# A four-layer graph network: layer 1's messages in PSUM, and one-hot shares on ScalarE in two sums

### What does this kernel compute?

```python
# layer 1, per edge (src, dst are the edge's two nodes)
gate = silu(edge_attr @ W1.T + b1) @ W2.T + b2
gate = gate + sum(emb[z[src]] * (emb[z[dst]] @ adaptW.T), -1)
msg  = gate * h[dst] * (cw * node_mult[dst])[:, None]
agg  = segment_sum(msg, src); tot = segment_sum(node_mult[dst], src)
# layer 2: out[dst] += (x @ W)[src] * dinv[src] * dinv[dst], and the loops
# layer 3: for each of 4 relations r: out_r[dst'] += h[src'] * where(relation == r, w, 0)
```

### What was edited?

In layer 1's edges the message is built in a PSUM tile of three banks, one for each sub-batch, in place of SBUF tiles for gate and message; the split in three parts is made for each sub-batch of 8 edges rather than once for all 24. The MLP's transposes and first stage have one PSUM bank each instead of two. In layer 2's sum VectorE makes the one-hots of 6 of 8 columns and ScalarE those of 2 (as Relu(1 - |code - iota|)), with four buffers instead of two. In layer 3's sum VectorE makes 7 and ScalarE 1.

```diff
@@ layer1_edges
-        message = sb("message", [P, B, H + 1])
+        (tp,), (hp,), gp_ps = ps("tp", 1), ps("hp", 1), ps("gp", 2)
+        banks = ctx.enter_context(nc.psum_tensor("e1message", [P, KB, 512], F32))
+        wide = banks[:, :, 0:SB * (H + 1)].rearrange("p k (b f) -> p k b f", f=H + 1)
...
-                    pe.wait_ge(turned_back, u + 1)
+                    pe.wait_ge(turned_back, u + 2)
...
-                    pe.wait_ge(act_done, u + 1)
+                    pe.wait_ge(act_done, u + 2)
...
-                step(v.tensor_scalar(message[:, 0:nb, H], row[:, s, 0:nb, H], 1.0, None, ALU.mult))
+                for k in range(-(-nb // SB)):
+                    n, b = min(SB, nb - k * SB), k * SB
+                    step(v.tensor_scalar(wide[:, k, 0:n, H], row[:, s, b:b + n, H], 1.0, None, ALU.mult))
...
-                    ins = v.tensor_tensor(gate[:, 0:n, :], gp_ps[q][:, 0:n * H].rearrange("p (b f) -> p b f", f=H),
-                                          bc(logit[:, b:b + n].unsqueeze(2), 2, H), ALU.add)
-                    step(ins)
+                    gate, all_of = wide[:, k, 0:n, 0:H], wide[:, k, 0:n, :]
+                    step(v.tensor_tensor(gate, gp_ps[q][:, 0:n * H].rearrange("p (b f) -> p b f", f=H),
+                                         bc(logit[:, b:b + n].unsqueeze(2), 2, H), ALU.add))
                     v.sem_inc(gate_used, 1)
-                    step(v.tensor_tensor(gate[:, 0:n, :], gate[:, 0:n, :], row[:, s, b:b + n, 0:H], ALU.mult))
-                    step(v.tensor_tensor(message[:, b:b + n, 0:H], gate[:, 0:n, :], bc(coef[:, b:b + n].unsqueeze(2), 2, H), ALU.mult))
-
-                for k in range(3):
-                    part = thirds[:, s, 0:nb, k * (H + 1):(k + 1) * (H + 1)]
-                    step(v.tensor_copy(part, message[:, 0:nb, :]))
-                    if k < 2:
-                        step(v.tensor_tensor(message[:, 0:nb, :], message[:, 0:nb, :], part, ALU.subtract))
+                    step(v.tensor_tensor(gate, gate, row[:, s, b:b + n, 0:H], ALU.mult))
+                    step(v.tensor_tensor(gate, gate, bc(coef[:, b:b + n].unsqueeze(2), 2, H), ALU.mult))
+                    for part in range(3):
+                        to = thirds[:, s, b:b + n, part * (H + 1):(part + 1) * (H + 1)]
+                        step(v.tensor_copy(to, all_of))
+                        if part < 2:
+                            step(v.tensor_tensor(all_of, all_of, to, ALU.subtract))
                 v.sem_inc(rec_ready, 1)
@@ layer2_sum, NV = 6
-        ring, hot = sb("ring", [P, 4, G, GW], BF16), sb("hot", [P, 2, G, P], BF16)
+        ring, hot = sb("ring", [P, 4, G, GW], BF16), sb("hot", [P, 4, G, P], BF16)
+        who = sb("who", [P, 4, G - NV])
...
+                        if b == NV:
+                            pe.wait_ge(hot_a, g + 1)
...
+            def onehot(g, u):
+                act.wait_ge(summed, g + 1)
+                act.activation(who[:, u, :], r.dcode[:, bass.ds(g * G + NV, G - NV)], ACT.Copy).then_inc(who_ready, 1)
+                act.wait_ge(who_ready, g + 1)
+                for b in range(NV, G):
+                    last = act.activation(hot[:, u, b, :], r.iota1[:, :], ACT.Abs, bias=who[:, u, b - NV:b - NV + 1], scale=-1.0)
+                last.then_inc(gap_ready, 1)
+                act.wait_ge(gap_ready, g + 1)
+                flat = hot[:, u, NV:, :].rearrange("p b f -> p (b f)")
+                act.activation(flat, flat, ACT.Relu, bias=1.0, scale=-1.0).then_inc(hot_a, 1)
...
             def onehot(g, u):
-                v.wait_ge(summed, g + 3)
-                v.tensor_tensor(hot[:, u, :, :], bc(r.iota1[:, :].unsqueeze(1), 1, G), bc(r.dcode[:, bass.ds(g * G, G)].unsqueeze(2), 2, P),
+                v.wait_ge(summed, g + 1)
+                v.tensor_tensor(hot[:, u, 0:NV, :], bc(r.iota1[:, :].unsqueeze(1), 1, NV), bc(r.dcode[:, bass.ds(g * G, NV)].unsqueeze(2), 2, P),
                                 ALU.is_equal).then_inc(hot_ready, 1)
@@ layer3_sum, NV = 7
+                        if k == 0:
+                            pe.wait_ge(hot_a, g + 1)
...
-                for b in range(G):
+                for b in range(NV):
                     last = v.tensor_scalar(hot[:, u, b, :], r.iota4[:, :], small[:, u, b:b + 1], None, ALU.is_equal)
...
+            def onehot(g, u):
+                act.wait_ge(summed, g + 3)
+                act.wait_ge(small_ready, g + 1)
+                for b in range(NV, G):
+                    last = act.activation(hot[:, u, b, :], r.iota4[:, :], ACT.Abs, bias=small[:, u, b:b + 1], scale=-1.0)
+                last.then_inc(gap_ready, 1)
+                act.wait_ge(gap_ready, g + 1)
+                flat = hot[:, u, NV:, :].rearrange("p b f -> p (b f)")
+                act.activation(flat, flat, ACT.Relu, bias=1.0, scale=-1.0).then_inc(hot_a, 1)
...
+            with act.Fori(0, NG // Q - 1) as i:
                 for q in range(Q):
+                    onehot(i * Q + (q + 2), q % 2)
+                    take(i * Q + q, q)
```

More of the change, by code:

```diff
@@ L1233, in layer1_edges @@
         same = sb("same", [P, 2, B])
-        prod, logit, coef, gate = sb("prod", [P, B, EM]), sb("logit", [P, B]), sb("coef", [P, B]), sb("gate", [P, SB, H])
+        prod, logit, coef = sb("prod", [P, B, EM]), sb("logit", [P, B]), sb("coef", [P, B])
         rec, slot = sb("rec", [P, 2, B, WR]), sb("slot", [P, 2, B], I32)
-        message = sb("message", [P, B, H + 1])
         zero = sb("zero", [P, CLEAR // 3])
@@ L1241, in layer1_edges @@
         attrT, hidden = sb("attrT", [2 * A, 2, SB // 2 * P]), sb("hidden", [2 * H + 1, 2, SB // 2 * P])
-        ps = lambda n: [ctx.enter_context(nc.psum_tensor(f"e1{n}{s}", [P, 512], F32)) for s in range(2)]
-        tp, hp, gp_ps = ps("tp"), ps("hp"), ps("gp")
+        ps = lambda n, k: [ctx.enter_context(nc.psum_tensor(f"e1{n}{s}", [P, 512], F32)) for s in range(k)]
+        (tp,), (hp,), gp_ps = ps("tp", 1), ps("hp", 1), ps("gp", 2)
+        banks = ctx.enter_context(nc.psum_tensor("e1message", [P, KB, 512], F32))
+        wide = banks[:, :, 0:SB * (H + 1)].rearrange("p k (b f) -> p k b f", f=H + 1)
         two = lambda n: [sem(f"e1_{n}{s}") for s in range(2)]
@@ L1296, in group @@
                     pairs = min(SB // 2, -(-(nb - k * SB) // 2))
-                    pe.wait_ge(turned_back, u + 1)
+                    pe.wait_ge(turned_back, u + 2)
                     for m in range(pairs):
                         b = k * SB + 2 * m
-                        last = pe.transpose(tp[q][0:2 * A, m * P:(m + 1) * P], attr[:, s, b:b + 2, :].rearrange("p b a -> p (b a)"), r.ident[:, :])
+                        last = pe.transpose(tp[0:2 * A, m * P:(m + 1) * P], attr[:, s, b:b + 2, :].rearrange("p b a -> p (b a)"), r.ident[:, :])
                     last.then_inc(turned, 1)
                     pe.wait_ge(turned_back, u + 3)
-                    pe.wait_ge(act_done, u + 1)
-                    pe.matmul(hp[q][0:2 * H, 0:pairs * P], lhsT=w1[:, :], rhs=attrT[:, q, 0:pairs * P], start=True, stop=True).then_inc(hid, 1)
+                    pe.wait_ge(act_done, u + 2)
+                    pe.matmul(hp[0:2 * H, 0:pairs * P], lhsT=w1[:, :], rhs=attrT[:, q, 0:pairs * P], start=True, stop=True).then_inc(hid, 1)
                     pe.wait_ge(act_done, u + 3)
@@ L1333, in group @@
                     act.wait_ge(turned, u + KB + 2)
-                    act.activation(attrT[:, q, 0:n], tp[q][0:2 * A, 0:n], ACT.Copy).then_inc(turned_back, 1)
+                    act.activation(attrT[:, q, 0:n], tp[0:2 * A, 0:n], ACT.Copy).then_inc(turned_back, 1)
                     act.wait_ge(gated, u + 1)
                     act.wait_ge(hid, u + 3)
-                    act.activation(hidden[0:2 * H, q, 0:n], hp[q][0:2 * H, 0:n], ACT.Silu, bias=b1[:, :]).then_inc(act_done, 1)
+                    act.activation(hidden[0:2 * H, q, 0:n], hp[0:2 * H, 0:n], ACT.Silu, bias=b1[:, :]).then_inc(act_done, 1)
             with act.Fori(0, NI - 1) as i:
@@ L1417, in _ @@
             with v.Fori(1, NI) as i:
-                step.enter(i - 1, 2 * (1 + B + 3 + 4 + 3 * KB + 5))
+                step.enter(i - 1, 2 * (1 + B + 3 + 3 + KB + 8 * KB))
                 for s in range(2):
@@ L1907, in layer2_sum @@
     Q = 4
+    NV = 6
     with ExitStack() as ctx:
         sb = lambda n, s, t=F32: ctx.enter_context(nc.sbuf_tensor("t2" + n, s, t))
-        ring, hot = sb("ring", [P, 4, G, GW], BF16), sb("hot", [P, 2, G, P], BF16)
+        ring, hot = sb("ring", [P, 4, G, GW], BF16), sb("hot", [P, 4, G, P], BF16)
+        who = sb("who", [P, 4, G - NV])
         banks = ctx.enter_context(nc.psum_tensor("t2ps", [P, 4, 512], F32))
         landed = [sem(f"t2_landed{q}") for q in range(4)]
-        summed, hot_ready, taken, dv = (sem("t2_" + n) for n in ("summed", "hot_ready", "taken", "dve"))
+        summed, hot_ready, who_ready, gap_ready, hot_a, taken, dv = (sem("t2_" + n) for n in ("summed", "hot_ready", "who_ready", "gap_ready", "hot_a", "taken", "dve"))
```

(50 more changed lines are left out.)

### What does the profiler show before the change?

One profiled execution on the slowest core, in us unless ns is written; L12 is line 12 of the kernel. 1 busy time (PEld: TensorE's weight loads), 2 busy tenths in 40 slices (PEclk: granted clock), 3 DMA queues, 4 the chain that ended last, 5 costly groups with the idle time before them and its releaser, 6 DMA issues. The chain is left out here.

```text
span 16630.8 us, 342426 instructions
## 1 busy us (share of the span) xinstructions
PE 10307.7 (62%) x106012; PEld 7727.3 (46%) x106013; DVE 9932.4 (60%) x25238; ACT 5046.3 (30%) x9317; POOL 9426.7 (57%) x9803
## 2 busy tenths in 40 slices
PE   4888889999924444444444333338866656666667
PEld 3766666666612222222222233336655545556666
DVE  3222233333325666666666577766767789999996
ACT  1555543333301111111111255535640024422222
POOL 2777776666646777777777644424530024455553
PEclk9999999999965555555555555559975555589998
DMA  3444444343324333333333233323455568843332
GB/s 104 155 148 151 151 132 128 121 128 124 125 43 129 119 126 120 121 125 119 127 119 122 96 109 109 110 68 139 159 144 158 158 188 269 270 129 91 91 91 64
DMA packets 929544, 2153.14 MB, mean 129 GB/s; under 512 B 277078, under 2 KB 294454, under 8 KB 911823
## 3 DMA queue, kind: packets, MB, share of 16 engines
q1 hardware_dynamic: 494774, 1070.80, 21.7%
q0 software_dynamic: 313120, 589.46, 12.1%
q10 hardware_dynamic: 121592, 492.18, 8.1%
HBM read 1066.31 MB, written 1085.40 MB: 129 GB/s over the span
## 5 line engine op out<-in xcount | busy, mean ns | idle before, releaser
L1353 POOL DMA_INDIRECT records_dram<-e1rec,e1slot x3125 | 3403.8, 1089 | 990.6 <-issue 951.3
L652 POOL DMA_INDIRECT g0ring<-rows_dram,g0idx x3125 | 2983.3, 955 | 1610.7 <-issue 932.0
L1308 PE MATMUL e1gp<-e1w,e1hidden 97*128 97x96 f32 x3126 | 786.4, 433 | 2146.9 <-DVEq L1405 1936.1
L1308 PEld LDWEIGHTS e1gp<-e1w,e1hidden 97*128 97x128 f32 x3126 | 695.9, 327 | 2778.5 <-issue 2142.1
L2171 DVE TENSOR_SCALAR t3hot<-r_iota,t3small 128x512 bf16<-128x512 bf16 x4448 | 1740.6, 460 | 19.9
L908 DVE SCALAR_TENSOR_TENSOR g0state<-g0state,g0flag,g0ring 128x48 f32<-128x48 f32 x3125 | 836.1, 268 | 1434.5 <-DMA g0ring<-rows_dram,g0idx 1344.4
L2158 PE MATMUL t3ps<-t3ring,t3hot 128*128 128x144 bf16 x17792 | 1210.1, 226 | 628.6 <-DVE t3hot L2171 628.6
L2115 POOL DMA_INDIRECT granules_dram<-g3rows,g3idx x556 | 540.4, 972 | 1800.7 <-DVE g3idx L2084 1772.9
L2208 POOL TENSOR_TENSOR acc<-acc,t3part 128x192 f32 x1668 | 1081.5, 648 | 752.7 <-ACT t3part L2192 549.3
L2158 PEld LDWEIGHTS t3ps<-t3ring,t3hot 128*128 128x128 bf16 x17792 | 1107.5, 98 | 731.2 <-DVE t3hot L2171 731.2
L896 DVE TENSOR_REDUCE r_pos<-g0ps 128x392 f32 (+1 forms) x784 | 444.3, 567 | 1480.6 <-PE g0ps L864 1480.6
(11 more groups left out here) (401 smaller groups left out, 25226.7 us busy)
## 6 DMA issues: line engine op xcount, KB each, us to landing
records_dram<-g0zero ACTq DMA_DIRECT2D x128, 1320.5 KB
s1ring<-records_dram SPq DMA_DIRECT2D x139, 1216.0 KB
granules_dram<-e1zero ACTq DMA_DIRECT2D x128, 1251.0 KB, 7.2
t2ring<-granules_dram SPq DMA_DIRECT2D x556, 288.0 KB, 2.8
t3ring<-granules_dram SPq DMA_DIRECT2D x556, 288.0 KB, 2.8
g3codes<-dst_codes_dram SPq DMA_DIRECT2D x556, 256.0 KB
spread_dram<-g0zero ACTq DMA_DIRECT2D x130, 1012.5 KB
e1spread<-spread_dram SPq DMA_DIRECT2D x130, 972.0 KB
```

The source lines that it names most:

```text
L652: gp.indirect_dma_start(ring[:, s, b, :], None, d.rows0, bass.IndirectOffsetOnAxis(ap=idx[:, s, b:b + 1], axis=0)).then_inc(gathered[s], 16)
L1308: last = pe.matmul(gp_ps[q][:, m * 2 * H:(m + 1) * 2 * H], lhsT=hidden[:, q, m * P:(m + 1) * P], rhs=w2[:, :], start=True, stop=True)
L1353: gp.indirect_dma_start(d.records, bass.IndirectOffsetOnAxis(ap=slot[:, s, b:b + 1], axis=0), rec[:, s, b, :], None).then_inc(scattered[s] ...
```

### How long did it take before?

| what | value |
|---|---|
| the profiled execution's own time | 16632.5 us |
| its span | 16630.8 us |
| mean granted TensorE clock | 0.724 |
| busy share PE / DVE / ACT / POOL | 62% / 60% / 30% / 57% |
| scatters of layer 1's edges (POOL) | 3125, 3403.8 us, mean 1089 ns |
| from 7000 to 8000 us (edges): DVE / ACT / POOL busy | 613.96 / 152.06 / 781.65 us |
| from 14700 to 16500 us (layer 3's sum): PE / DVE / ACT / POOL busy | 1202.30 / 1771.44 / 360.19 / 1073.51 us |
| ScalarE, 128x384 f32 to bf16 / 128x576 f32 | 491 / 652 ns |
| ScalarE, Abs of 128x128 in layer 1's sum | 1498, 449.0 us busy |

### What was expected?

Prediction: GpSimd's scatters bound layer 1's edges, TensorE waits for the one-hot in layer 2's sum, VectorE bounds layer 3's; 16640 - 310 - 210 - 200 = 15920 us, 8 times in 10 between 15820 and 16090.

### Faster or slower?

New time over old: 0.9647, so faster.

The changed kernel takes 16048.11 us (median of 4 runs, 16044.93 to 16056.62), the kernel before 16637.94 us (now the median of 4 runs). The ratio is 0.9647, with a 95% interval of 0.963 to 0.9664: 590 us less. The profiled run spans 16044.5 us against 16630.8.

The account below looks back on a forecast made before the run.

Parts of the forecast that it names:

- the cause given for the largest of them: Layer 1's edges: GpSimd's scatters take longer beside VectorE operations that read two SBUF tiles, mean 1089 ns against 0.97 us undisturbed.
- Edges, forecast 310 us: Layer 1's edges: the message in PSUM takes 2.4 us off each of 130 groups, about 310 us.
- 2.4 us of a group's 2.9 us of excess: Layer 1's edges: of 24 x 0.12 = 2.9 us scatter excess per group, the change removes 2.4.
- 0.5 us a group to the product of the embeddings: Layer 1's edges: 0.5 us of scatter excess per group stays, left to the product of the embeddings.
- VectorE's further operations fit in its wait: Layer 1's edges: smaller operations cost VectorE about 3 us more per group, inside its 9.70 us wait for an old scatter.
- single MLP banks cost nothing: Layer 1's MLP: TensorE and ScalarE already take the stages one behind the other, so one bank each costs nothing.
- Layer 2's sum, forecast 210 us: Layer 2's sum: a group takes 1.89 us while TensorE waits for the one-hot; 0.38 x 556 = about 210 us saved.
- with the addition and its gaps: Layer 2's sum: VectorE's six of eight columns take about 0.93 us, 1.45 us with the addition and its gaps.
- ScalarE's chain: Layer 2's sum: copy, two Abs, Relu and three handoffs take about 1.5 us; at 2.3 us, a new bound and slower.
- Layer 3's sum, forecast 200 us: Layer 3's sum: VectorE is the bound; one of eight columns goes to ScalarE, 0.36 x 556 = 200 us saved.
- 0.39 us per column: Layer 3's sum: VectorE's price per column, 1740.6 / 4448 = 0.39 us.
- ScalarE had room: Layer 3's sum: ScalarE can take one column of eight, with about 1.9 us of work beside 3.0.

### Why was the prediction right, and where it was off?

The forecast was 15920 us, between 15820 and 16090; it came to 16048 us. The direction held, and so did the three stages that give the gain and the cause given for the largest of them. In the other two stages a step failed, and both terms were too large. The three terms were 720 us together and measured 592: 38 too little and 59 and 108 too much. That the time still lay in the range, by 42 us, is in part luck, as 42 us of the edges' gain came from a delay that the forecast had left standing.

**The main cause.** 348 of the 590 us come from layer 1's edges, where GpSimd's scatters follow one another without a wait and set the pace. A scatter that begins while VectorE reads two SBUF tiles waits for that operation to end. The change gives VectorE's products and subtractions one operand in PSUM, and the mean scatter falls from 1089 to 978 ns; 3125 x 0.111 us = 348 us. With the message put back into SBUF alone the kernel took 16238 us, against 16048. With the split made in the old long operations it took 16268 us with the message in SBUF and 16037 with the message in PSUM. (In these last two kernels layer 2's sum is 30 us shorter for a reason that is open, so they compare with each other.) So it is above all the placement that counts: from the long operations in SBUF to those in PSUM the stretch of scatters fell from 4256 to 4024 us, by 232, and the shorter pieces took it to 4008, by 16. The remaining 100 us lie between the kernel before (4356 us) and the changed order of operations with everything still in SBUF (4256 us). They are for the most part a matter of timing: both kernels have subtractions of 1.38 us, and 259 scatters met one in each, but with 990 ns left to wait in the kernel before and 648 ns in the other, which is 88 us. What shifted the scatters was not tried.

The Trainium skill, in "SBUF — State Buffer", section "Who interferes with whom", states that a VectorE instruction with two SBUF inputs contends with a GpSimd instruction that reads SBUF, and that one with at most one SBUF input, outside the modes that use both ports, does not. By this rule the scatter, which reads its slots from SBUF, is delayed by the old subtraction and not by the new one; the traces agree, with 1.92 and 0.97 us.

**Edges, forecast 310 us, measured 348.** The forecast took 2.4 us of a group's 2.9 us of excess off the scatters. That step held: beside the operations that now have an operand in PSUM the scatters had 245.2 + 47.5 + 15.0 = 307.7 us of excess in the kernel before, and have none in the changed one. The forecast left 0.5 us a group to the product of the embeddings. That product's delays fell as well, from 57.7 to 15.7 us in all, since the scatters now stand at other places beside it; this is the 42 us that the forecast did not count on. It also named that product alone. The spreading of h's rows reads two SBUF tiles too and cost 11.0 us before and 13.4 us after. The forecast that VectorE's further operations fit in its wait held, though they were more than its 3 us a group: over all groups the wait for old scatters went from 1240 to 337 us, which is 903 us, of which 348 are the shorter stretch and 555, or 4.3 us a group, VectorE's own further operations and gaps. That single MLP banks cost nothing was only read from the order of the stages; no run undid it alone.

**Layer 2's sum, forecast 210 us, measured 151: the step that failed is that VectorE's round takes 1.45 us "with the addition and its gaps".** From start to start a group took 1.86 us before and takes 1.59 now. The one-hot was sized well (0.93 us forecast, 0.959 measured). But beside the one-hot and the addition the forecast left 0.32 us of a round, where the kernel before had 1.86 - 1.225 - 0.197 = 0.44 and the changed one has as much. That made VectorE's round the bound in place of ScalarE's chain, from which the forecast took its 0.38 us a group (1.89 - 1.5): the chain measures 1.38 us from the start of its copy to the end of its Relu. The gaps are VectorE's own: of every four groups, one one-hot has 1.2 us ahead of it, and the records there are a branch of 56 ns, a load of the next offsets of 344 ns and register arithmetic. The profile puts this gap down to TensorE, but in the changed kernel that one-hot waits for a sum that VectorE's own addition just ahead of it had already waited for. So only the one-hot's own 0.266 us came off, 148 us. ScalarE's chain as the bound is out: with one of eight columns on ScalarE instead of two the stage became longer by 74 us, as VectorE's 134 ns more a group have it.

**Layer 3's sum, forecast 200 us, measured 92: the step that failed is "0.39 us per column", counted as 0.36 us saved in each group.** That mean holds two things: 0.262 us for the column itself, start to start, and the stalls that GpSimd's additions give VectorE, three a group with eight columns as with seven. One column less is worth 0.262 x 556 = 146 us. And the stalls grew: over 342 ns for a column and 160 for the small subtraction they were 528 us before and 474 + 108 = 582 us after, because 262 of the 556 small subtractions now begin inside an addition and take 572 ns, where none was held up before. Whether the shorter round or ScalarE's further work moved them there was not tried. 146 - 54 = 92 us is the measured gain. With the additions left out the columns took 348 ns, the small subtraction 169, and the stage fell from 1713 to 1259 us, near TensorE's own 1179 us. That ScalarE had room held: its three operations there take 1.98 us a group, 1.9 forecast.

The Trainium skill says in the same section, of VectorE in the modes that use both ports, that whoever issues first gets the shared ports for the whole instruction and the other is blocked. The trace of layer 3 agrees with such blocking: a column held up by a GpSimd addition inside which it began ended 150 to 154 ns after it. The scatter that waits for the end of a subtraction on two SBUF tiles is the same the other way round.

### What carries over to other kernels?

Where GpSimd sets the pace, look at which of VectorE's operations read two SBUF tiles (or, like the conversion of 378 ns, convert from SBUF) at the moment when GpSimd's begin; one operand in PSUM took that delay away even where it made VectorE itself slower. How much there is to gain depends on where GpSimd's operations happen to begin: about 90 us came and went here with the order of VectorE's operations alone. Before a mean is used as a price per piece, look at the shortest and the median duration: 342 ns median against 460 mean and 710 at most said that about a third of the columns or more carried something that need not go away with the column (it was 1662 of 4448). And where an idle time comes once for each turn of a loop, look for the loop's own work in it before believing the engine that the profile names.

### What did the runs show of the hardware?

- The waiting is for the end of the operation, and only of one already under way: with 0.99 us of a subtraction left the scatter took 0.95 us more, with 0.46 left 0.34, and with 0.26 of a conversion left 0.12. An operation on two SBUF tiles that began 15 ns before the scatter or later delayed it in none of 32 cases. Of the 32 scatters in the changed kernel that began 125 to 140 ns after the reduction of the products did (one SBUF input, 0.95 us) none was longer.
- A conversion of 392 elements from f32 to bf16 takes 378 ns from SBUF and 568 ns from PSUM. The faster one delayed 387 of the 388 scatters that began inside it; of 421 that began 100 ns or more inside the slower one, none was delayed.
- Layer 2's sum took 885 us in four kernels and 855 us in the two with the split for 24 edges, with the same code for that stage in all six. The difference is 0.2 us for each turn of the loop, in VectorE's gaps: 0.29 against 0.19 us from the start of the branch to the next record, and 0.23 against 0.11 ahead of one of the one-hots. Why is open.
